# Two cross-attention layers whose batches share one slot table: the table exchanged for another one

### What does this kernel compute?

```
x = x + attention0(layernorm(x), ctx, ctx)      # 16 heads of 16, LoRA added to the weights
x = x + sqrt((xn @ cos(theta'))**2 + (xn @ sin(phi'))**2)
x = x + attention1(layernorm(x), ctx, ctx)      # 16 heads of 16, rotary positions on q and k
x = x + gelu(q16(xn) @ q8(W_in) + b_in) -> q16 -> @ q8(W_out) + b_out
```

```
q, k, v = xn @ Wq + bq, ctx @ Wk + bk, ctx @ Wv + bv     # 256 x 256 each
s = q @ k.T / 4                                          # 16 heads of 256 x 256
out = softmax(s) @ v @ Wo + bo
```

### Which lines change?

All three tables, `PLACE`, `BANK` and `HELD`, are exchanged in both layers. The code that reads them is the same, and so are all instructions, their sizes and their number on each engine; what differs is their order, the batch that a piece is ahead, and the banks.

```diff
 PLACE = (
-    {"xn": (3, 0), "xT": (4, 9), "xTh": (4, 9), "xTl": (3, 5), "q0": (3, 7), "q1": (3, 7), "ctx": (3, 1),
+    {"xn": (3, 11), "xT": (4, 12), "xTh": (4, 12), "xTl": (4, 12), "q0": (3, 3), "q1": (3, 5), "ctx": (4, 13),
...
 BANK = (
-    {"xT": 0, "q": 2, "k": 1, "v": 2, "mT0": 2, "mT1": 2, "o": 1},
-    {"xT": 2, "q": 1, "k": 0, "v": 0, "mT0": 0, "mT1": 1, "o": 2},
+    {"xT": 0, "q": 0, "k": 0, "v": 2, "mT0": 2, "mT1": 2, "o": 1},
+    {"xT": 0, "q": 1, "k": 2, "v": 1, "mT0": 1, "mT1": 2, "o": 0},
```

### What does the profiler show before the change?

How to read it: one execution, slowest core, us unless ns; L and a number is a source line. 1 busy time by engine, 2 the same in 40 slices (tenths; PEclk the granted TensorE clock), 3 DMA queues, 4 the chain that set the end, 5 groups by cost and what they waited for, 6 DMA issues and landing times. The chain is left out here.

```text
span 1989.7 us, 39510 instructions
## 1 busy us (share of the span) xinstructions
PE 1665.4 (84%) x13992; PEld 1259.2 (63%) x13992; DVE 1316.0 (66%) x2605; ACT 1219.0 (61%) x2189; POOL 831.3 (42%) x664
## 2 busy tenths in 40 slices
PE   0799999999999948957889999999989848884987
PEld 0567767766666526845666666666666526663987
DVE  5367776767777626853666676676776635776986
ACT  0166666666666518933666666666666527885975
POOL 0334554545545210025466566566566212221432
PEclk9889999999999858975989999999999768997999
DMA  6456676666666410025766776666776413556775
GB/s 193 89 127 153 154 155 147 150 146 153 145 151 154 95 39 0 0 73 109 148 143 140 149 147 142 145 151 142 151 150 132 94 42 127 219 221 278 254 250 194
DMA packets 152462, 281.25 MB, mean 141 GB/s; under 512 B 39888, under 2 KB 66128, under 8 KB 144080
## 3 DMA queue, kind: packets, MB, share of 16 engines
q1 hardware_dynamic: 152288, 278.96, 56.2%
HBM read 89.99 MB, written 59.77 MB: 75 GB/s over the span
## 5 line engine op out<-in xcount | busy, mean ns | idle before, releaser
L585 DVE TENSOR_REDUCE L_negm<-L_s_bank 128x2 f32<-128x512 f32 x1024 | 666.0, 684 | 431.3 <-PE L_s_bank L403 423.2
L506 ACT ACTIVATE L_prob<-L_t_bank 128x512 f32<-128x512 f32 x1024 | 576.6, 601 | 262.3 <-PE L_t_bank L419 255.0
L403 PE MATMUL L_s_bank<-L_kst,L_qst 48*128 48x256 f32 x2048 | 466.9, 333 | 45.9 <-DVE L_negm L585 33.6
L419 PE MATMUL L_t_bank<-L_qst,L_kst 50*128 50x256 f32 x2048 | 453.0, 328 | 24.6 <-DMA L_qst<-L_mT 20.6
L403 PEld LDWEIGHTS L_s_bank<-L_kst,L_qst 48*128 48x128 f32 x2048 | 309.7, 198 | 198.9 <-DVE L_negm L585 92.0
L419 PEld LDWEIGHTS L_t_bank<-L_qst,L_kst 50*128 50x128 f32 x2048 | 302.0, 196 | 43.4 <-DMA L_qst<-L_mT 25.3
L487 PE MATMUL L_eo<-L_prob,L_vext 128*17 128x256 f32 x4096 | 261.2, 391 | 5.4 <-ACT L_prob L506 5.3
L297 POOL TENSOR_TENSOR L_kqr<-L_kqr,L_cs 128x1024 f32<-128x1024 f32 x32 | 75.6, 2361 | 265.1 <-DMA L_kqr<-L_kq 265.1
L1219 PE MATMUL G_acc<-G_w_out,G_hhl 128*128 128x256 f32 x1024 | 134.4, 292 | 43.0 <-DVE G_hhl L1188 43.0
L487 PEld LDWEIGHTS L_eo<-L_prob,L_vext 128*17 128x17 f32 x4096 | 105.5, 99 | 102.5 <-issue 9.8
L516 ACT ACTIVATE L_osb<-L_eo 128x512 f32<-128x512 f32 x128 | 76.5, 598 | 145.6 <-PE L_eo L487 145.6
(11 more groups left out here) (155 smaller groups left out, 2661.5 us busy)
## 6 DMA issues: line engine op xcount, KB each, us to landing
L_kst<-L_hl SPq DMA_DIRECT2D x384, 128.0 KB, 3.5
L_qst<-L_hl SPq DMA_DIRECT2D x384, 128.0 KB, 4.3
hidden_scratch<-G_hid SPq DMA_DIRECT2D x32, 1024.0 KB, 3.9
G_hid<-hidden_scratch SPq DMA_DIRECT2D x32, 1024.0 KB, 7.4
c_scratch<-L_cT SPq DMA_DIRECT2D x32, 512.0 KB, 2.8
L_rb<-r_scratch SPq DMA_DIRECT2D x64, 256.0 KB
L_cT<-c_scratch SPq DMA_DIRECT2D x32, 512.0 KB, 3.3
L_kqr<-L_kq SPq DMA_DIRECT2D x64, 256.0 KB, 4.9
```

The costliest lines, as they stand in the source:

```text
L403: mm = pe.matmul(s_bank[k % 2][:, t, :], qst[n % 2][rows, j, t, P * qt:P * (qt + 1)], kst[n % 2][rows, j, t, :], start=True, stop=True)
L419: mm = pe.matmul(t_bank[k % 2][:, t, :], kst[n % 2][rows, j, t, P * kt:P * (kt + 1)], qst[n % 2][rows, j, t, :], start=True, stop=True)
L506: act.activation(prob[h][:, kt, j, :, :], t_bank[k % 2][:, :, :], ACT.Exp, scale=HD ** -0.5).then_inc(sem["act_p"], 1)
L585: dve.tensor_reduce(negm[:, h, 0, :].rearrange("p (j t q) -> p j t q", j=HJ, t=KT)[:, j, :, qt], s_bank[k % 2][:, :, :], AX.X, ALU.max, ne ...
```

### How fast was the old version?

| | us |
|---|---|
| three executions | 1990.53, 1995.51, 1996.17 |
| profiled execution, device time | 1991.47 |
| its span, first to last instruction | 1989.7 |
| layer 0 of attention, its 32 steps with exponentials and their drain | 107.3 to 733.1 |
| cos-sin block | 733.1 to 864.6 |
| layer 1 of attention, the same | 932.6 to 1625.3 |
| quantised block | 1625.3 to 1989.7 |

### What happened to the run time?

Faster: a run takes 1.4% less time than it did.

The changed kernel takes **1966.53 us**, the median of 4 runs (1964.41 to 1967.66), beside 1995.84 us for the kernel before in the same session: a ratio of 0.9856, 95% interval 0.9836 to 0.9877. It is faster by 1.4%, and by more than the prediction said (1981, range 1945 to 2012). Its profiled execution took 1967.07 us, 24.4 us less than the one of before, with a span of 1965.3 us.

What follows compares the result with a forecast made beforehand. Layer 0 was held bound by TensorE, layer 1 by a loop outside it through single `L_kq` and `L_hl`. 1991.5 - 30 (layer 0) + 16 (layer 1) + 2 (ends) = 1979.5, put at 1981 us; range 1945 to 2012.

Steps and rivals of the forecast that it cites:

- Layer 0: 18.86 - 0.7 - 0.3 - 0.2 + 0.25 = 17.9: Layer 0's step in us: three waits shrink, one is new; bounds 17.2 and 18.7, -30 us over 31 steps.
- Rival C: Layer 0 gives nothing back: k0 waits 1.0 us because `ym` waits for rb; step 18.7, 2006 us; chance 0.16.
- The new wait: Layer 0: k0 waits for the context's split on the one `L_cT`, 0.25 us a step, at most 1.0.
- o0's 0.7: Layer 0: o0's wait for GpSimd's `yl`, 0.7 us a step, goes because `yl` is done well ahead.
- the clock's 0.6: Layer 0: slow TensorE clock costs 0.6 us a step; about half, 0.3 us, goes with o0's wait.
- the 0.6 of waits for the banks' readers: Layer 0: scores wait about 0.6 us a step for readers of their two banks; 0.2 us goes.
- 4.3 us after `hl`, against 3.94: Layer 1: rot is issued later after `hl` because k's evacuation moves; claimed cost +0.4 us a step.
- my 20.45 us: Layer 1: one round of the loop from `hl` over rot, rb1, rotations and `hh` to the next `hl`'s end.
- Rival A: Layer 1: without rb behind it rot lands 1.1 us sooner; step 20.65, 1947 us; chance 0.22.
- Rival B: Layer 1: idle ahead of slot 6 slows TensorE's clock on the loop; step 23.2, 2015 us; chance 0.16.
- +0.6 for slow clock on the loop and -0.5 for `hh`: Layer 1, per step: 4.1 us of uncovered TensorE work partly at half clock, against `hh` being late less often; net +0.1.
- Ends: +2 forecast: Filling and draining: same fill depth; three more `bn`,`ag` pairs instead of one follow layer 0's last `xa`, +2 us.

Runs made afterwards that it cites:

- l0_new: New rows of the three tables for layer 0 only, old ones for layer 1, against the kernel before: 1969.71 us, ratio 0.9861.
- experiment 6: Kernel before with only layer 0's output pieces taking a batch one step older (`yl` done well ahead of o0), old banks: 1986.67 us, ratio 0.9953.
- l1_new: New rows of the three tables for layer 1 only, old ones for layer 0, against the kernel before: 1993.86 us, ratio 0.9995.
- a_extra: Changed kernel with one more 256 KB load issued right behind rot in layer 1: 1967.92 us, ratio 0.9869 to the kernel before.
- a_ct2: Changed kernel with a second `L_cT` buffer in layer 0: 1960.25 us, ratio 0.9828 to the kernel before.
- a_ke8: Changed kernel with layer 1's evacuation of k one exponential earlier (slot 8 for 9): 1957.28 us, ratio 0.9807 to the kernel before.
- ct2_ke8: Changed kernel with a second `L_cT` in layer 0 and layer 1's k evacuated in slot 8: 1953.09 us, ratio 0.9769 to the kernel before.
- a_xt: Changed kernel with layer 1's transpose of x and its evacuations one and two slots earlier: 1969.71 us, ratio 0.9874 to the kernel before.
- best1: Changed kernel with layer 0's second `L_cT`, layer 1's k evacuated in slot 8 and its transpose of x earlier: 1972.71 us, ratio 0.989.

### Why was the prediction right and where it was wrong?

*Right in sign and in layer 0.* "Layer 0: 18.86 - 0.7 - 0.3 - 0.2 + 0.25 = 17.9" came out at 17.98, -27.5 for -30. The signs it named are there: no row of o0 for `yl`, k0's wait in the range given, a clock of 0.99 (though 0.97 in l0_new, with the same tables). Rival C has fallen: `ym` waits for rb at times, but k0 never waits over 0.2. The new wait was well sized (0.25, row 0.16, worth 0.21).

*Right in sum, wrong in its terms, and so in part by luck.* The step that failed is "o0's 0.7 goes. With it goes about half of the clock's 0.6, 0.3 us". Taken alone, this was worth 0.28 a step, since two waits for ScalarE to empty a shared bank stood behind it. I read PLACE closely and passed over BANK and HELD. The other half may have come with the banks, the third thing that the change moved; by the rows of experiment 6 their new waits were 15.8 us / 31 = 0.5 a step, which is argued from them and not run. "Of the 0.6 of waits for the banks' readers I take 0.2 off" went the other way: that wait grew from 4.6 to 13.4 us, 0.28 a step. All of TensorE's idle time in the 31 steps fell from 32.7 to 22.3 us, 0.34 a step where the terms of waits came to 0.65, and its busy time by 0.55 a step where 0.3 was forecast. Less than half of that 0.55 is the clock's (by the granted clock in three digits, 0.973 and 0.985, low clock cost 15.8 and 8.4 us, so 0.24 a step less), and 0.12 is the 3.7 us of work that left the stretch. The rest is open.

*Wrong in layer 1: +16 forecast, -5.0 measured.* "4.3 us after `hl`, against 3.94" was right as far as it goes (+0.5 measured, for +0.4). The step that failed is the one that puts rot's issue on the loop, so that all of this is paid in every step. rot's landing was taken as a duration from its issue (5.76 us from rot to rb1); it is a time behind st0's landing, as long as rot is issued within 2.5 us of st0's last. Of my 20.45 us the part from `hl` to rb1 was right as a sum, and wrong as two terms that could be moved apart. Rival A had the size of the faster landing (1.1 forecast, 0.84 measured) with the wrong cause for most of it, and missed that 0.51 of it only undoes the later issue. What spoke for it was misread, too: 5.76 us counts from the first of rot's two DMAs. In the trace of the kernel before, the second is issued at 1354.03 and lands at 1359.14, 5.1 us later, the first takes 4.6, and the median is 4.9; neither is plainly late.

*Rival B* asked for more slow clock at a step of 23.2 us. The clock was 0.93 in both. Nor was the idle time ahead of slot 6: it was at o0, at the end of the step, on a bank again. The terms +0.6 for slow clock on the loop and -0.5 for `hh` can't be told apart from these traces; `hh` came 0.2 later, not sooner. B's reading of the trace near 410 was off as well: the slow clock did not come 2 us behind o0's wait and hold for 4. The first matmul at the end of the wait is slow already (0.55 us, 0.36 in the earlier trace rows), and six L392 still take 1.21 for 0.88 at 417.7; of the stretch between, the granted clock is 0.50:

```profile
411.86 0.55 PE L390 MATMUL L_misc<-L_bohl,L_pick 128*128 128x256 f32 x1 [1.50 <-POOL L_yhl L346]
...
417.71 1.21 PE L392 MATMUL L_misc<-L_wo,L_yhl 128*128 128x256 f32 x6
```

*Ends: +2 forecast, +8.0 measured.* The tail of `bn` and `ag` is there (+1.9), but layer 0's drain ahead of it is 2.9 shorter. What I missed is layer 0's fill: "the same depth" is true, but x^T, k and q now share one bank, so that in the empty pipeline each waits until the one before is evacuated. The first `hh`, at 72.77 us before, starts at 76.94:

```profile
73.07 2.93 PE L385 MATMUL L_misc<-L_cT,L_wk 128*128 128x256 f32 x12 [1.41 <-DVE L_xT L597]
76.92 2.93 PE L385 MATMUL L_misc<-L_xT,L_wq 128*128 128x256 f32 x12 [0.93 <-ACT L_kq L526]
```

Layer 1's drain is 3.1 longer and the block behind it 1.2; I have not followed them up.

Summed up, the forecast lay 12.4 us above the profiled execution: 21.0 too high in layer 1, 2.5 too low in layer 0's steps and 6.0 in the ends (rounded). A part of the larger error is covered by two that went the other way.

### What carries over to other kernels?

Before you cost a transfer that is issued later, look whether anything stands ahead of it on its queue: if its landing keeps its distance from its neighbour's and not from its own issue, moving the issue is free up to a point, here 2.5 us behind the neighbour's last issue. Where a table of buffers or banks changes with a table of slots, follow each sharer to the evacuation that it waits for, in the steady step and in the empty pipeline; a wait that you remove has often another right behind it. And where two rounds are close to each other (here the loop's 21 us and TensorE's, which came to 22.0 once the loop was broken), breaking one gives nothing until the other is shorter too, and can cost much if the edit lengthens a third.

### What was not expected of the hardware?

TensorE's clock did not follow its waits in layer 1. With o0's idle 1.25 us in each step the granted clock of the 31 steps was 0.93 in the change, 0.92 to 0.93 in three more kernels with its layer 1 (l1_new, a_extra, a_ct2), and 0.95 and 0.96 with k's evacuation earlier (a_ke8, ct2_ke8). With that wait taken away it was 0.89 (a_xt) and 0.90 (best1), and the matmuls took the time that the wait had left. Each is one profile. In layer 0 the clock rose from 0.97 to 0.99 as the waits went, but it differs as much between profiles of the same tables: 0.96 to 0.98 in three with the old ones, 0.97 to 0.99 in six with the new ones, and 0.96 in ct2_ke8, which has one wait less. The cause stays open.

Among batches 4 to 29 rot landed 2.1 to 2.5 us behind st0 on average in nine kernels with different work around it, and 2.6 with a load right behind it (a_extra), at an issue from 0.8 to 2.0 us behind st0's last one.
